# A mixture-of-experts kernel on one core: weights of shared tiles copied inside SBUF by two engines, and rows gathered four tiles ahead

## The diff under test

The copies: the 9 transfers by SP are gone, and with them the semaphore `staged`. The weights of the three groups are copied from `w0_sb`, `w1_sb` and `wo_sb` into the same buffers by a new step `stage(sl)`, which stands in DVE's list behind the scatter rows of tile t-1 and in ACT's list ahead of the silu of tile t. In the step of a tile at place n of its group of four (n = 0 to 3), DVE copies w0 of group n+1 (two copies of 128x512, for n up to 2) and half of wo of group n (one copy of 128x512, for n from 1); ACT does the same with w1 and the other half of wo. Each reads the expert's number into a register first (`value_load`). `hidden` of a mixed tile waits for `w0_copied` and `w1_copied`, its `output` for both `wo_copied`.

The gathers: `gx` and `gidx` have four buffers (two of them in `normed`, which is free by then), and rows are fetched four tiles ahead. `run_slots` loops over tiles 4 to 19 alone and writes the rest out; with 34 tiles the second loop is not used any more.

```diff
-    STAGED = 3 * (PER - 1)
+    GX = 4
...
-        gx = [pt[:, 7, i] for i in range(2)]
+        gx = [pt[:, 7, i] for i in range(2)] + [normed[:, i] for i in range(2)]
...
-            with engine.Fori(0, NMIX - 1) as i:
+            with engine.Fori(0, NMIX - 2) as i:
                 for c in range(EVERY, 2 * EVERY):
                     step(Slots(i, c))
-            for c in range(AFTER, AFTER + 2):
+            for c in range(AFTER - EVERY, AFTER + 2):
                 step(Slots(0, c))
-            with engine.Fori(0, (NT - 2 - AFTER - 2) // 2) as i:
-                for c in range(AFTER + 2, AFTER + 4):
-                    step(Slots(i, c, 2))
-            for c in range(NT - 2, NT + 1):
+            rounds = (NT - GX - AFTER - 2) // EVERY
+            if rounds > 1:
+                with engine.Fori(0, rounds) as i:
+                    for c in range(AFTER + 2, AFTER + 2 + EVERY):
+                        step(Slots(i, c, True))
+            else:
+                rounds = 0
+            for c in range(AFTER + 2 + EVERY * rounds, NT + 1):
                 step(Slots(0, c))
...
-            sp.wait_ge(rowl_out, 48)
-            sp.wait_ge(slots_done, 1)
-            sp.wait_ge(q_split, ST)
-            for j in range(NMIX):
-                if j > 0:
-
-                    sp.wait_ge(y_full, EVERY * j)
-                for c in range(1, PER):
-                    e = sp.value_load(expert_of[0:1, PER * j + c:PER * j + c + 1])
-                    for to, weights, n in ((w0_st, w0_view, KC), (w1_st, w1_view, KC), (wo_st, wo_view, FC)):
-                        sp.dma_start(to[c - 1], weights[:, bass.ds(e * n, n), :]).then_inc(staged, 16)
...
-                if sl.has(-2):
-
-                    g.wait_ge(x_turned, sl.t - 1)
+                if sl.has(-GX):
+
+                    g.wait_ge(x_turned, sl.t - GX + 1)
                 g.sem_inc(pool_waited, 1)
-                g.indirect_dma_start(gx[sl.par], None, xrow, bass.IndirectOffsetOnAxis(ap=gidx[sl.par][:, 0:1], axis=0)
-                                     ).then_inc(gx_in[sl.par], 16)
+                g.indirect_dma_start(gx[sl.buf], None, xrow, bass.IndirectOffsetOnAxis(ap=gidx[sl.buf][:, 0:1], axis=0)
+                                     ).then_inc(gx_in[sl.buf], 16)
...
-            gather(Slots(0, 0))
-            gather(Slots(0, 1))
+            for c in range(GX):
+                gather(Slots(0, c))
...
-                if sl.has(2):
-                    gather(sl.at(2))
+                if sl.has(GX):
+                    gather(sl.at(GX))
...
+            def stage(sl):
+
+                n = sl.c % EVERY
+                if n < PER - 1:
+                    e = a.value_load(expert_of[0:1, bass.ds(PER * sl.j + n + 1, 1)])
+                    for k in range(KC):
+                        a.activation(w1_st[n][:, k, :], w1_sb[:, bass.ds(e * KC + k, 1), :].rearrange("p o f -> p (o f)"),
+                                     ACT.Copy).then_inc(w1_copied, 1)
+                if 0 <= n - 1 < PER - 1:
+                    e = a.value_load(expert_of[0:1, bass.ds(PER * sl.j + n, 1)])
+                    a.activation(wo_st[n - 1][:, FC // 2:, :], wo_sb[:, bass.ds(e * FC + FC // 2, FC // 2), :],
+                                 ACT.Copy).then_inc(wo_copied[1], 1)
+
             evac_x(Slots(0, 0))
+            a.wait_ge(rowl_out, 48)
+            a.wait_ge(x2l_out, 48)
+            a.wait_ge(slots_done, 1)
+            a.wait_ge(w_in, W_LOADS * 16)
 
             def experts(sl):
                 if sl.has(-1):
                     evac_inter(sl.at(-1))
+                if not sl.plain and sl.c < AFTER:
+                    stage(sl)
...
+                v.tensor_copy(gidx[sl.buf][:, :], tokg[:, bass.ds(sl.col, 1)]).then_inc(gidx_done, 1)
+
+            def expert_block(sl, c):
+                return v.value_load(expert_of[0:1, bass.ds(PER * sl.j + c, 1)])
+
+            def stage(sl):
+
+                n = sl.c % EVERY
+                if n < PER - 1:
+                    e = expert_block(sl, n + 1)
+                    for k in range(KC):
+                        v.tensor_copy(w0_st[n][:, k, :], w0_sb[:, bass.ds(e * KC + k, 1), :].rearrange("p o f -> p (o f)")
+                                      ).then_inc(w0_copied, 1)
+                if 0 <= n - 1 < PER - 1:
+                    e = expert_block(sl, n)
+                    v.tensor_copy(wo_st[n - 1][:, 0:FC // 2, :], wo_sb[:, bass.ds(e * FC, FC // 2), :]).then_inc(wo_copied[0], 1)
...
-                if sl.has(2):
-                    next_gather(sl.at(2))
+                if sl.has(GX):
+                    next_gather(sl.at(GX))
...
                     v.tensor_scalar(y_sb[done.par], y_ps[done.par][:, 0, :], wslot[:, bass.ds(done.col, 1)], None,
                                     ALU.mult).then_inc(y_done, 1)
+                if not sl.plain and sl.c < AFTER:
+                    stage(sl)
...
-                    pe.wait_ge(staged, (sl.j + 1) * STAGED * 16)
+                    pe.wait_ge(w0_copied, (sl.j + 1) * KC * (PER - 1))
+                    pe.wait_ge(w1_copied, (sl.j + 1) * KC * (PER - 1))
...
                 if sl.mixed:
+                    for half in wo_copied:
+                        pe.wait_ge(half, (sl.j + 1) * (PER - 1))
```

More of the change, by code:

```diff
@@ L238, in xattn_ffn_kernel @@
         late_idx = sb("late_idx", [P, 1], u32)
-        gidx = [sb(f"gidx{i}", [P, 1], u32) for i in range(2)]
+        gidx = [sb(f"gidx{i}", [P, 1], u32) for i in range(GX)]
         sidx = [sb(f"sidx{i}", [P, 1], u32) for i in range(2)]
@@ L341, in xattn_ffn_kernel @@
         gidx_done = sem("gidx_done")
-        gx_in = [sem(f"gx_in{i}") for i in range(2)]
+        gx_in = [sem(f"gx_in{i}") for i in range(GX)]
         x_turned = sem("x_turned")
@@ L354, in xattn_ffn_kernel @@
         late_done = sem("late_done")
-        staged = sem("staged")
+        w0_copied = sem("w0_copied")
+        w1_copied = sem("w1_copied")
+        wo_copied = [sem(f"wo_copied{i}") for i in range(2)]
         late_out = sem("late_out")
@@ L380, in xattn_ffn_kernel, with __init__ @@
         class Slots:
[L382 to L385, removed]
+            def __init__(self, i, c, plain=False):
+                self.i, self.c, self.plain = i, c, plain or c >= AFTER + EVERY - 1
+                self.t, self.par, self.buf = EVERY * i + c, c % 2, c % GX
+                self.turn = i + c // GX + 1
                 self.peeled = isinstance(i, int)
-                if step == EVERY and c < AFTER + EVERY - 1:
-                    self.mixed = c % EVERY == EVERY - 1
-                    self.j = i + c // EVERY
+                self.j = i + c // EVERY
+                self.mixed = not self.plain and c % EVERY == EVERY - 1
+                if self.plain:
+                    self.col = self.t
+                else:
                     self.col = self.j if self.mixed else NMIX + (EVERY - 1) * self.j + c % EVERY
-                else:
-                    self.mixed = False
-                    self.col = self.t
             def at(self, d):
-                return Slots(self.i, self.c + d, self.step)
+                return Slots(self.i, self.c + d, self.plain)
             def has(self, d):
@@ L756, in gather @@
                 g.wait_ge(gidx_done, sl.t + 1)
-                if sl.has(-2):
-                    g.wait_ge(x_turned, sl.t - 1)
+                if sl.has(-GX):
+                    g.wait_ge(x_turned, sl.t - GX + 1)
                 g.sem_inc(pool_waited, 1)
-                g.indirect_dma_start(gx[sl.par], None, xrow, bass.IndirectOffsetOnAxis(ap=gidx[sl.par][:, 0:1], axis=0)
-                                     ).then_inc(gx_in[sl.par], 16)
+                g.indirect_dma_start(gx[sl.buf], None, xrow, bass.IndirectOffsetOnAxis(ap=gidx[sl.buf][:, 0:1], axis=0)
+                                     ).then_inc(gx_in[sl.buf], 16)
             def scatter(sl):
                 g.wait_ge(y_done, sl.t + 1)
[L767 to L771, removed]
+                if not sl.plain and sl.c > EVERY and sl.c % EVERY == 1:
+                    g.wait_ge(late_out, sl.j * 16)
                 g.wait_ge(y_out, sl.t * 16)
@@ L1197, in _ @@
             v.wait_ge(told_full, 1)
-            for i in range(2):
-                v.tensor_copy(gidx[i][:, :], pv_ps[:, 0, NMIX + i:NMIX + i + 1]).then_inc(gidx_done, 1)
+            for c in range(GX):
+                sl = Slots(0, c)
+                if not sl.mixed:
+                    v.tensor_copy(gidx[c][:, :], pv_ps[:, 0, sl.col:sl.col + 1]).then_inc(gidx_done, 1)
             then(v.tensor_copy(tok[:, :], pv_ps[:, 0, 0:NTL]))
@@ L1233, in next_gather @@
             def next_gather(sl):
-                if sl.has(-2):
-                    v.wait_ge(gx_in[sl.par], (sl.upto - 1) * 16)
-                v.tensor_copy(gidx[sl.par][:, :], tokg[:, bass.ds(sl.col, 1)]).then_inc(gidx_done, 1)
+                if sl.has(-GX):
+                    v.wait_ge(gx_in[sl.buf], (sl.turn - 1) * 16)
```

(4 more changed lines are left out.)

3 lines of the change are left out of this document (2 added, 1 removed).

## The program it belongs to

```python
x = x + _L0_xattn_ref(_layernorm(x, axis=-1), ctx_2048, ctx_2048)
x = x + _L0_ffn_ref(_layernorm(x, axis=-1), L0_ffn_gate_kernel, ...)

def _L0_ffn_ref(x, gate_kernel, w0_kernel, w1_kernel, wo_kernel):
    gate_logits = jnp.einsum('bsd,de->bse', x, gate_kernel)
    top_k_weights, top_k_indices = jax.lax.top_k(gate_logits, TOP_K)
    top_k_weights = jax.nn.softmax(top_k_weights.astype(jnp.float32), axis=-1)
    ...
    h0 = jnp.einsum('bsd,edm->bsem', x, w0_kernel)
    h1 = jnp.einsum('bsd,edm->bsem', x, w1_kernel)
    inter = jax.nn.silu(h0) * h1
    out = jnp.einsum('bse,bsem,emd->bsd', combine, inter, wo_kernel)
```

## Where the time went without the edit

| | |
|---|---|
| median of 3 runs | 545.23 us (542.31 to 545.26) |
| the profiled execution | 543.45 us, of which its span 541.7 us |
| instructions | 10573 |
| busy in the span | PE 83%, DVE 52%, ACT 43%, POOL 39% |
| mean granted clock of PE | 0.91 of full speed |

### One profiled run, no edit

One profiled execution on the slowest core, in us unless ns is written; L12 is line 12 of the kernel. 1 busy time (PEld: TensorE's weight loads), 2 busy tenths in 40 slices (PEclk: granted clock), 3 DMA queues, 4 the chain that ended last, 5 costly groups with the idle time before them and its releaser, 6 DMA issues. The chain is left out here.

```text
span 541.7 us, 10573 instructions
## 1 busy us (share of the span) xinstructions
PE 447.4 (83%) x3468; PEld 215.1 (40%) x3469; DVE 282.0 (52%) x596; ACT 232.0 (43%) x457; POOL 210.5 (39%) x236
## 2 busy tenths in 40 slices
PE   4848988999989999775889959869598696998991
PEld 4312333443434433332345523435344252454560
DVE  7798988989888997476952211212112121212220
ACT  2655898888868898450032211212112121221220
POOL 8474030816442243932113324243242332444522
PEclk9765999999979999786699988989789899999998
DMA  8756587779785432799093573854839457322231
GB/s 247 218 173 186 140 203 194 251 211 259 210 242 173 130 126 80 262 400 366 23 347 61 159 240 58 279 128 140 267 58 292 117 159 246 58 38 51 40 39 19
DMA packets 61536, 93.27 MB, mean 172 GB/s; under 512 B 7161, under 2 KB 42298, under 8 KB 61498
## 3 DMA queue, kind: packets, MB, share of 16 engines
q1 hardware_dynamic: 47866, 66.80, 40.4%
q0 software_dynamic: 11328, 23.86, 17.6%
q10 hardware_dynamic: 2304, 2.10, 1.2%
HBM read 67.84 MB, written 24.58 MB: 171 GB/s over the span
## 5 line engine op out<-in xcount | busy, mean ns | idle before, releaser
L990 DVE TENSOR_REDUCE mx<-max_ps 128x4 f32<-128x1024 f32 x128 | 150.1, 1216 | 19.1 <-PE max_ps L1312 19.1
L847 ACT ACTIVATE pt<-ring_ps 128x512 f32<-128x512 f32 x256 | 139.1, 598 | 31.2 <-PE ring_ps L1436 27.5
L1579 PE MATMUL max_ps<-w_sb,pt 128*128 x224 | 102.0, 598 | 1.0 <-ACT pt L911 0.9
L774 POOL DMA_INDIRECT out<-rb,sidx x34 | 53.7, 1579 | 123.3 <-DMA out<-rb,sidx 43.7
L1268 DVE TENSOR_TENSOR pt<-pt,max_ps 128x512 f32<-128x512 f32 x34 | 23.4, 688 | 135.9 <-issue 98.1
L1453 PE MATMUL pv_ps<-pt,w_sb 128*27 128x256 f32 (+2 forms) x1024 | 80.9, 400 | 1.1 <-ACT pt L847 0.5
L1312 PE MATMUL max_ps<-K,Q 48*128 48x256 bf16 x512 | 53.4, 289 | 11.1 <-DVE mx L990 11.1
L1436 PE MATMUL ring_ps<-Q,K 50*128 50x256 f16 x512 | 52.8, 287 | 11.1 <-ACT pt L847 8.6
L1579 PEld LDWEIGHTS max_ps<-w_sb,pt 128*128 128x128 f32 x224 | 40.3, 190 | 43.6 <-issue 43.3
L918 ACT ACTIVATE pt<-ring_ps 128x512 f32<-128x512 f32 x34 | 20.3, 597 | 78.7 <-PE ring_ps L1539 78.7
L761 POOL DMA_INDIRECT pt<-xrow,gidx x34 | 34.4, 1012 | 36.9 <-DVE gidx L1199 19.6
(11 more groups left out here) (211 smaller groups left out, 583.6 us busy)
## 6 DMA issues: line engine op xcount, KB each, us to landing
Q<-in_L_ffn_w_kernel SPq DMA_DIRECT2D x24, 512.0 KB, 6.2
w_sb<-in_L_ffn_w_kernel POOLq DMA_DIRECT2D x16, 512.0 KB, 10.5
K<-k_img SPq DMA_DIRECT2D x14, 448.0 KB, 6.3
Q<-q_img SPq DMA_DIRECT2D x14, 448.0 KB, 8.0
Q<-in_L_ffn_wo_kernel SPq DMA_DIRECT2D x12, 512.0 KB, 8.1
K<-in_L_ffn_w_kernel SPq DMA_DIRECT2D x12, 512.0 KB, 10.9
k_img<-kpart SPq DMA_DIRECT2D x28, 192.0 KB, 3.8
q_img<-qpart SPq DMA_DIRECT2D x28, 192.0 KB, 3.5
```

The lines of the kernel that those rows point to most:

```text
L774: g.indirect_dma_start(xacc, bass.IndirectOffsetOnAxis(ap=sidx[sl.par][:, 0:1], axis=0), y_sb[sl.par], None, compute_op=ALU.add).then_inc( ...
L847: a.activation(pt[:, (2 * i + h) % PTN, :, :], bank(key)[:, :, :], ACT.Exp, scale=SCALE).then_inc(ring_read, 1)
L990: v.tensor_reduce(mx[:, t % 2, :, :, p].rearrange("q mt h -> q h mt"), max_ps[n % 2][:, :, :, :], axis=AX.X, op=ALU.max).then_inc(max_read, 1)
L1579: last = nc.tensor.matmul(flat(max_ps[sl.par][:, bank_of]), lhsT=xT[sl.par][:, k * P:(k + 1) * P], rhs=weight(w, e, KC, k), start=(k == 0) ...
```

## A guess before measuring

PE was taken to set the pace, stopped by mixed-tile weights, gathered rows and issue gaps, then slowed by half clock. Saving 51.1 - 13.5 - 3 = 34.6 us from 543.45 gave 509, range 500 to 523.

## On the chip

The edit saved 6.4% of the run time.

The changed kernel takes **509.42 us** (median of 4, 508.29 to 511.08), the kernel before 545.25 (median of 4, 542.31 to 546.26): a ratio of 0.9357, 95% interval 0.9317 to 0.9396. The forecast was 509, its range 500 to 523. The profiled execution took 510.04 us, its span 508.0 (541.7 before).

A forecast was written before the change was run, and what follows sets the result against it.

The forecast's parts named there:

- The stop-free round: Four tiles on PE without any stop would take 24.17 us, in place of 33.2 in the kernel before.
- PE's wait for the copies: Ahead of each of six mixed tiles PE waits 2.25 us for DVE's late rows, register load and two w0 copies: 13.5 us.
- Half clock: PE's products at half clock behind the remaining stop in each round: 3 us, between 0 and 5.
- The sum: Whole kernel: 51.1 us saved, less 13.5 for copy waits and 3 for half clock, gives 34.6 us gained.
- With either part the 14.2 us and the gaps behind them go: In PE's tiles, copies alone or four-ahead gathers alone would remove the 14.2 us of gathered-row waits and following gaps.
- ACT at nothing: ACT's nine added copies per mixed tile, 0.60 us each, were taken to cost no time.
- Fast copies: Rival: DVE's copies take no more than 485 ns, loads hidden and clock kept, giving 501.5 us; chance 0.15.
- DVE and POOL block each other: Rival: DVE's second w0 copy waits out POOL's 1.58 us scatter issue, PE's wait is 3.8 us, time 520.4; chance 0.20.
- Scatters as the bound: Rival: POOL's scatter chain stays at 7.10 us each, rounds 35.5 us, time 551, deciding from 6.8 us; chance 0.05.
- DVE waits for scatters in the rounds: Sign on DVE in the rounds of four tiles that would show the prediction wrong; no size given.

The follow-up runs named there:

- e3: The changed kernel with DVE's copies moved from behind the scatter rows of the tile before to ahead of them: 492.43 us, ratio 0.9050 to the kernel before.
- e5: e2 with weight transfers for the first mixed tile alone, whose weights the five others use, so some rows come out otherwise: 493.78 us.
- e4: The changed kernel with DVE's copies written as a maximum of the source with itself, same result, two operands read: 513.13 us.
- e7: The changed kernel with the register for the w0 copies loaded ahead of the scatter rows, copies and rows left in place: 507.78 us.
- e1: The changed kernel with its copies, but rows gathered two tiles ahead with two buffers: 516.68 us, ratio 0.9454 to the kernel before.
- e2: The changed kernel without copies: gathers four ahead, weights by nine SP transfers as before; 530.83 us, ratio 0.9763 to the kernel before.
- e6: e3 with rows gathered two tiles ahead in place of four: 510.84 us, ratio 0.9397 to the kernel before.

## Afterwards

### Why the prediction was right, point by point

**The stop-free round** was the heaviest term and holds: 24.17 us by the rows of before, 24.23 in e3 and 24.07 in e5. So does the sum: 51.1 us were to go with all stops gone; from before to e3 the span loses 53.4, of which 1.95 lie ahead of the tiles, so 51.5.

**PE's wait for the copies** was forecast as 2.25 us, six times, 13.5. It was 2.14, 12.8 in all. The mechanism is the one forecast, but that the size fits so well is luck: two errors cancel. The copies were priced by the product, 2 x 0.688; they took 0.86 together in most rounds (0.89 in the one shown), and the Trainium skill's rule that the prediction weighed against that row (VectorE: DVE Perf Modes, "The perf-mode tier table") had it right: 0.43 measured, 0.42 by the estimate from it, and 0.69 for the form with two operands in e4. The 419 ns that the prediction held against the rule belong to an operation with two more operands, `mv` and `rstd`: it takes as long for 256 columns as the copy does for 512, so it gave no price for a copy. What was left out is the step from the last copy's end to PE's first product: 0.45 us in the changed kernel, 0.46 in e4 (322.63 to 323.09), 0.44 in e7 (320.52 to 320.96). The register load, taken as 0.3, is 0.38. In the round shown 0.38 + 0.89 + 0.45 = 1.72 of the 2.14, and 0.42 are left for rows that end late, which were put at 0.57 (they end at 319.74, the wait begins at 319.33). These are the terms at the four mixed tiles inside the loop; at the first and the last, which are written out, the load leaves 0.22 and the last step is 0.66, and the waits are 1.89 and 2.40. e4 and e7 moved two of the terms, and the wait went with them: +0.40 for 0.43 more of copy, and -0.30 in e7, where 0.38 of load went and the copies beside POOL got longer by 0.15 or more in the loop.

**Half clock** was put at 3 us, a third of before's. One slow round and the slow step behind tile 23 give 1.7 + 1.7 = 3.4. Which rounds it strikes changes from run to run (none of the five in e7's profile, two in e4's), so this term moves by 1.7 us with each.

**The sum.** 51.5 - 12.8 - 3.4 = 35.3. The tiles began 2.06 us later than before in the two profiled executions, which leaves 33.2; measured are 33.7. That start doesn't go with the edits: over the nine profiles here it lies anywhere from 269.61 (e3, with all copies) to 275.60 (e1), and e5, with none, has 274.23. The forecast was 34.6; with a start like before's this profile would have come to 508 us in place of 510, well inside the range, so that the forecast was hit to within 1 us is in part chance.

**"With either part the 14.2 us and the gaps behind them go"** was wrong in that form, though the forecast, with both parts, did not hang on it. Four ahead alone does take them away, but most of it turns into waits for weights (e2). The copies alone leave part of them (e1), and more the fewer other stops there are (e6): a gather behind the late scatter is late whether or not weights are on the way. Nor is it shown that the transfers were the cause of most of them. In e1 1.8 of the 14.2 us are left, but there PE stands 12.8 us for copies and so gives the rows time; in e6, without transfers and without that stop, it is 8.7 us with 4.4 in the gaps:

```profile
PE ring_ps L1559 <- DMA pt<-xrow,gidx: 8.7, 6, 1.8
```

What stands is that the transfers slow the scatters: the late one waits 5.5 us a time with them (22.2 us in four in e2, 27.6 in five before) and 3.0 without (12.2 in four, shown above).

**ACT at nothing** holds: `inter` waits 16.4 us for the silu, and e3, with the same copies on ACT, is at the floor.

**The rivals.** *Fast copies* had the price of the copy right (427 ns, under its 485) and the time wrong (501.5), since it hid the load and had no release. *DVE and POOL block each other*: they do, at a lower price. A scatter that starts inside the second copy of a pair takes up to 1.83 us in place of 1.58, and the more is left of the copy, the longer. Beside the one at 309.21, shown above:

```profile
308.71 0.86 DVE L1262 COPY Q<-w_sb 128x512 f32 x2 [0.43 <-issue]
...
361.12 0.86 DVE L1262 COPY Q<-w_sb 128x512 f32 x2 [0.34 <-issue]
```

```profile
361.80 1.65 POOL L766 DMA_INDIRECT out<-rb,sidx  x1 [3.70 <-issue]
```

At 309.21 the copies have 0.36 us to go and the scatter is 0.25 longer, at 361.80 they have 0.18 and it is 0.07 longer; all eleven such scatters of the changed kernel are longer by what is left less 0.12, to within 0.06 us, and without copies (before, e5) none takes over 1.64. The other way round a pair of copies that starts 0.12 us behind a late scatter loses 0.33, at 0.26 to 0.29 behind 0.15 to 0.17, and at 0.45 behind nothing: it does not wait out the 1.58. By the Trainium skill (SBUF — State Buffer, "SBUF: two separate sides") the one that comes second waits for the whole instruction of the other. The traces agree where POOL comes second, and not where DVE does. The price is low since a copy is short; in the changed kernel it falls on POOL, which has time. *Scatters as the bound*: 4.5 to 4.8 us apart where they queue, as forecast, far from the 6.8 at which they would decide; no run made them slower with the copies in place, so that threshold itself wasn't tried.

**A sign that came.** "DVE waits for scatters in the rounds" was to show the prediction wrong, and the list of waits has it, three times 1.4 us:

```profile
DVE sidx L1318 <- DMA out<-rb,sidx: 4.3, 3, 1.4
```

```profile
313.33 0.15 DVE L1318 CAST sidx<-K 128x1 uint32 x1 [1.43 <-DMA out<-rb,sidx]
```

It cost nothing. PE's product with wo, for which the operation waits too, ended at 313.07, and elsewhere the operation comes 0.24 us behind that product as well (327.20, then 327.44); the floor kernel e5 has three such waits.

### What to carry to other kernels

Read the floor first: a round with no stop in it, put together from the undisturbed pieces of the trace before, was within 0.1 us of what the floor kernels ran at, and the rest is a matter of which stops stay. When work is moved to another engine, what counts is not its length but what stands ahead of it in that engine's queue: the same copies and loads cost nothing that shows ahead of rows for which nobody is in a hurry, and 15.7 us behind them (from the tiles' start to the span's end, e3 against the changed kernel). Remove one of two waits that lie in series only after asking whether the other covers it (of the 19.2 us of waits that e2 took from PE, all but 2.4 came back), and ask again once the other is gone (four ahead saved 4 us in the rounds of the changed kernel and 13.5 in e3's).

### What the runs showed of the hardware that was not expected

From the end of the last DVE copy to the start of the PE product that waits for it pass 0.44 to 0.46 us inside the loop, in three kernels alike, and 0.66 to 0.70 at the first and last mixed tile, outside it; PE's wait contains it. A register load from SBUF on DVE leaves 0.38 us of nothing in its timeline ahead of the copy that uses the address, and in a place where DVE waits in any case it leaves none. A POOL scatter that starts inside a DVE copy is longer by nearly what is left of the copy (0.25 us with 0.36 left, 0.07 with 0.18). ACT copies 128x512 f32 out of SBUF in 0.62 us, against 0.60 from PSUM; DVE in 0.43.
